# Slicing of the first group moved among the experts, and one gelu bank of each unit split by GpSimd

### What is the reference?

```python
x = x + gnn0(layernorm(x), adj)
x = x + ffn0(layernorm(x))       # gelu(x @ W1[e] + b1[e]) @ W2[e] + b2[e], nine experts, exact gelu
x = x + gnn1(layernorm(x), adj)
# last part, on layernorm(x):
fx = x @ W_fx.T + b_fx                                      # eight heads of 64
sw = softmax((xm @ W_slice.T + b_slice) / temp, axis=-1)    # 64 slices for each head
st = einsum('bhnc,bhng->bhgc', fx, sw) / (sw.sum(2) + 1e-05)[..., None]
ot = hydra(st)                   # in-projection, conv, silu, scans both ways, gate, norm, out-projection
out = einsum('bhgc,bhng->bhnc', ot, sw) @ out_w.T + out_b
```

### What does the change do?

The slicing of group 0 moves from the second block into the first, in among the last experts of group 1. It gets buffers and PSUM banks of its own there (logits and the transposed weights in bank 6, values and the transposed states in bank 7, the sums in both). ScalarE makes one gelu instead of two of the first bank of each unit, in f32 into SBUF, and GpSimd makes its high and low part. GpSimd also makes both parts of the transposed slice states, from an f32 copy of ScalarE. The output weights (P6) are loaded, scaled and split in the second block. All order lists are new; the second attention of group 1 still lies mostly in the second block.

```diff
 FIRST_ORDER = {
...
-        Y-4 H-6 Y-5 H-7 Y-6 H-8 Y-7 H-0' Y-8 A18' H-1' Y-0' H-2' A19' Y-1' C3 H-3' C4 H-4' Y-2' H-5' Y-3' C6 Y-4'
-        C8 H-6' Y-5' H-7' Y-6' H-8' Y-7' C12 Y-8'""",
...
+        H-6 Y-4 Y-5 H-7 Y-6 H-8 Y-7 H-0' Y-8 A18' H-1' Y-0' H-2' A19' C3 H-3' Y-1' H-4' C4 C6 Y-2' C8 H-5' Y-3'
+        H-6' C12 Y-4' Fa-0 Y-5' Fa-1 H-7' Fb-0 Y-6' Ft-0 Fc-0 H-8' Fb-1 Ft-1 Fc-1 Fa-2 Y-7' Fa-3 Fb-2 Y-8' Fc-2
+        Ft-2 Fb-3 Fc-3 C3' Ft-3""",
...
+        C7 C8 H-5' P5-2 P4-0 C12 H-6' Fa-0 Fe-0 Fa-1 Fe-1 H-7' Ft-0 Fc-0 H-8' Ft-1 Fc-1 Fe-2 Fa-2 Fa-3 Fe-3 P5-3
+        Fc-2 Ft-2 Fc-3 C3' Ft-3""",
...
-    "gpsimd": """P1-0 P1-1 K0 P1-2 A1-0 A1-1 P1-3 P1-4 W-0 P0-0 A12-0 A12-1 A1' W-1 V-0 V-1 P1-5 W-2 W-3 W-4 W-5 A12' P6-0
-        W-6 W-7 W-8 P5-0 P5-1 P0-1 P0-2 C1 P6-1 P5-2 P4-0 C10 P5-3 P6-2 Z0 P6-3""",
+    "gpsimd": """P1-0 P1-1 K0 P1-2 A1-0 A1-1 P1-3 P1-4 W-0 P0-0 A12-0 A12-1 A1' W-1 L-0 P1-5 W-2 V-0 L-1 V-1 W-3 W-4 L-2
+        L-3 W-5 L-4 A12' W-6 W-7 L-5 L-6 W-8 P5-0 L-7 P0-1 L-8 L-0' L-1' C1 L-2' L-3' P5-1 P0-2 L-4' L-5' C10
+        P4-0 L-6' Fe-0 Fe-1 L-7' L-8' Fc-0 P5-2 Fc-1 Fe-2 Fe-3 P5-3 Fc-2 C1' Fc-3""",
...
+def slicing_tensor(pe, m):
+    f, v = m.f, m.v
+
+    def early(g, t):
+        return not g and t % 2 == 0
+
+    def Fa(g, t):
+        T = TPG * g + t
+
+        pe.wait_ge(v.xlo, g + 1)
+        if not T:
+            pe.wait_ge(m.w.weff, 3)
+            pe.wait_ge(m.w.wfx_lo, 1)
+        if early(g, t):
+            after(pe, f.swp, T)
+        else:
+            after(pe, f.em, T)
+        three(pe, m.bank[LOGITS[g]][:], m.h3hi[:, tok(T)], m.h3lo[:, tok(T)], m.weff_hi[:], m.weff_lo[:], True,
+              True).then_inc(f.lg_ps, 1)
+
+        if early(g, t) or t == 0:
+            after(pe, f.UT_out, T)
+        elif not g or t < 3:
+            pe.wait_ge(f.fx, T)
+        else:
+            pe.wait_ge(f.UT_out, T - 2)
+        three(pe, m.bank[VALUES[g]][:], m.h3hi[:, tok(T)], m.h3lo[:, tok(T)], m.wfx_hi[:], m.wfx_lo[:], True,
+              True).then_inc(f.fx_ps, 1)
+
...
+def slicing_gpsimd(pool, m):
+    f = m.f
+
+    def Fe(g, t):
+        T = TPG * g + t
+        pool.wait_ge(f.rden, T + 1)
+        after(pool, f.swT_ps, T - 1)
+        pool.tensor_tensor(m.sw[t % 2][:], by_head(m.em[t % 2][:]), spread(m.rden[t % 2][:]),
+                           ALU.mult).then_inc(f.sw, 1)
+
+    def Fc(g, t):
+        T = TPG * g + t
+        pool.wait_ge(f.UT_out, T + 1)
+        pool.tensor_copy(m.UT_hi[g][:, :, tok(t)], m.UT_wide[:]).then_inc(f.UT_hi, 1)
+        pool.wait_ge(f.UT_hi, T + 1)
+        pool.tensor_tensor(m.UT_lo[g][:, :, tok(t)], m.UT_wide[:], m.UT_hi[g][:, :, tok(t)],
+                           ALU.subtract).then_inc(f.UT_lo, 1)
+
...
+            def L(g, e):
+                unit = E9 * g + e
+                after(pool, u.y_ps, unit - 2)
+                pool.wait_ge(c.gelu, FFC * unit + 1)
+                pool.tensor_copy(m.g_hi[e % 3][:, 0, :], m.g_wide[:]).then_inc(p.pool_hi, 1)
+                pool.wait_ge(p.pool_hi, unit + 1)
+                pool.tensor_tensor(m.g_lo[e % 3][:, 0, :], m.g_wide[:], m.g_hi[e % 3][:, 0, :],
+                                   ALU.subtract).then_inc(p.pool_lo, 1)
...
-                    after(pe, p.lo, FFC * (unit - 1) + k + 1)
+                    if unit and k == 0:
+                        pe.wait_ge(c.gelu, FFC * (unit - 1) + 1)
+                    elif unit:
+                        pe.wait_ge(p.lo, LOWS * (unit - 1) + k)
...
-                after(pe, p.lo, FFC * unit + FFC)
+                pe.wait_ge(p.lo, LOWS * unit + LOWS)
+                pe.wait_ge(p.pool_lo, unit + 1)
...
             def H(g, e):
                 unit = E9 * g + e
                 after(act, u.y_ps, unit - 2)
+                after(act, p.pool_lo, unit)
                 for k in range(FFC):
                     after(act, c.hidden_ps, FFC * unit + k + 1)
                     bias = m.b1[:, e * FFC + k:e * FFC + k + 1]
+                    if k == 0:
+                        act.activation(m.g_wide[:], psH[0][:], ACT.Gelu, bias=bias).then_inc(c.gelu, 1)
+                        continue
                     act.activation(m.g_hi[e % 3][:, k, :], psH[k][:], ACT.Gelu, bias=bias)
                     act.activation(psH[k][:], psH[k][:], ACT.Gelu, bias=bias).then_inc(c.gelu, 1)
...
-                for k in range(FFC):
-                    after(dve, c.gelu, FFC * unit + k + 1)
+                for k in range(1, FFC):
+                    dve.wait_ge(c.gelu, FFC * unit + k + 1)
...
-                dve.wait_ge(s.UT_hi, T + 1)
-                dve.tensor_tensor(m.UT_lo[g % 2][:, :, tok(t)], b_fx[:].rearrange("p (k c) -> p k c", c=P),
-                                  m.UT_hi[g % 2][:, :, tok(t)], ALU.subtract).then_inc(s.UT_lo, 1)
...
 LAST_ORDER = {
...
-    "tensor": """Fa-0 Fa-1 Fa-2 Fb-0 C3' Fb-1 C4' Fc-0 Ft-0 C6' Fa-3 Ft-1 Fc-1 Fb-2 C8' Ft-2
-        Fb-3 Fc-2 Ft-3 C12' Fc-3 Fa-0' DT Fa-1' X-0 X-1 Fb-0' X-2 Fa-2' Fb-1' Fc-0'
...
+    "tensor": """C4' DT X-0 C6' C8' X-1 X-2 C12' Fa-0' X-3 Fa-1' X-4 Fb-0' DA Fa-2' Fb-1' Fc-0' Sm-0 Sx-0 Sx-1 Fa-3' Sx-2
+        Sx-3 Ft-0' Sm-1 Fc-1' Ft-1' Z-0 Z-1 Sm-2 Fb-2' Sb-0 Z-2 Ft-2' Sc-0 Fc-2' Fb-3' Sm-3 Sb-1 Fc-3' Z-3 Sc-1
...
-    "vector": """C0' C1' Fa-0 C2' Fa-1 Fe-0 Fe-1 Fa-2 Fb-0 Fe-2 Fb-1 C5' Fc-0 Fa-3 C7' Fe-3 Fb-2 Fc-1 C9' C10' Fb-3 C11'
-        Fc-2 C12' Fc-3 Fa-0' DT Fa-1' D1 Fe-0' Fe-1' X-0 D2 Fb-0' X-1 Fa-2' Fb-1' X-2 D3 Fe-2' Fc-0' X-3 X-4
...
+    "vector": """C5' DT D1 C7' X-0 C9' C10' C11' X-1 C12' D2 Fa-0' X-2 Fa-1' Fe-0' D3 X-3 Fe-1' Fb-0' X-4 Fa-2' Sm-0 Fb-1'
...
+    "scalar": """DT C6' C7' X-0 C8' Xs-0 P6-0 X-1 C12' X-2 Xs-1 Fa-0' De Fe-0' X-3 P6-1 Fe-1' Xs-2 Fa-1' X-4 Xs-3 Fa-2' DA
...
+            def P6(_g, k):
+                act.wait_ge(m.wo_in[k % 2], 16 * (k // 2) + 16)
+                act.activation(m.wo_stage[k % 2][:], m.wo_stage[k % 2][:], ACT.Copy,
+                               scale=m.norm_w[:, k:k + 1]).then_inc(w.scaled, 1)
+                act.wait_ge(w.scaled, k + 1)
+                act.copy(m.wo_hi[:, k, :], m.wo_stage[k % 2][:]).then_inc(w.wo_hi, 1)
...
-        m.c_bank = [m.bank[7]] * (GROUPS - 1) + [m.bank[6]]
+        m.c_bank = [m.bank[7]] * (GROUPS - 1) + [m.bank[0]]
```

More of the change, by code:

```diff
@@ L103 @@
+    "sync": """K0 W-0 K5 K2 K1 W-1 K3 W-2 P0-0 W-3 W-4 W-5 W-6 P5-0 W-7 P1-0 W-8 P5-1 P5-2 P5-3 Z0""",
 }
@@ L244, in C3 @@
         after(pe, v.xlo, g)
-        if not last_group(g):
+        if last_group(g):
+            pe.wait_ge(m.gelu, FFC * E9 * GROUPS)
+        else:
             after(pe, m.b.biased, g + 2)
@@ new lines, in slicing_tensor, with Fb, Ft @@
+def slicing_tensor(pe, m):
[18 more added lines that the diff above has]
+            pe.wait_ge(f.fx, T)
+        else:
+            pe.wait_ge(f.UT_out, T - 2)
+        three(pe, m.bank[VALUES[g]][:], m.h3hi[:, tok(T)], m.h3lo[:, tok(T)], m.wfx_hi[:], m.wfx_lo[:], True,
+              True).then_inc(f.fx_ps, 1)
+    def Fb(g, t):
+        T = TPG * g + t
+        pe.wait_ge(f.sw, T + 1)
+        pe.wait_ge(f.fx, T + 1)
+        if early(g, t):
+            pe.wait_ge(f.em, T + 2)
+            pe.wait_ge(f.fx, T + 2)
+        elif not g:
+            pe.wait_ge(f.swp, T)
+            pe.wait_ge(f.UT_out, T)
+        elif t == 1:
+            pe.wait_ge(f.U, T)
+        else:
+            pe.wait_ge(f.swp, T)
+        for h in range(HEADS):
+            for b in range(2):
+                rows = half_rows(b)
+                last = pe.matmul(m.bank[SUMS[g] + h // 4][rows, (h % 4) * HPW:(h % 4 + 1) * HPW], m.sw[t % 2][rows, h, :],
+                                 m.fx[t % 2][rows, h, :], start=True, stop=True)
+        last.then_inc(f.st_ps, 1)
+    def Fc(g, t):
+        T = TPG * g + t
+        pe.wait_ge(f.U, T + 1)
+        if g and t < 2:
+            pe.wait_ge(f.fx, T + 3)
+        elif g:
+            pe.wait_ge(f.UT_out, T)
+        for k in range(KT):
+            last = pe.transpose(m.bank[VALUES[g]][:, k * P:(k + 1) * P], m.U[t % 2][:, k * P:(k + 1) * P], m.ident[:])
+        last.then_inc(f.UT_ps, 1)
+    def Ft(g, t):
+        T = TPG * g + t
+        pe.wait_ge(f.U, T + 1)
+        if g and t == 0:
+            pe.wait_ge(f.U, T + 2)
+        elif g and t == 1:
+            pe.wait_ge(f.swp, T)
+        for k in range(KT):
+            last = pe.transpose(m.bank[SUMS[g]][:, k * P:(k + 1) * P],
+                                m.sw[t % 2][:, 2 * k:2 * k + 2, :].rearrange("p h g -> p (h g)"), m.ident[:])
+        last.then_inc(f.swT_ps, 1)
+    return dict(Fa=Fa, Fb=Fb, Fc=Fc, Ft=Ft)
@@ new lines, in slicing_scalar, with Fa, Fc, Ft @@
+def slicing_scalar(act, m):
+    f = m.f
+    def Fa(g, t):
+        T = TPG * g + t
+        act.wait_ge(f.fx_ps, T + 1)
+        after(act, f.st_ps, T - 1)
+        act.copy(m.fx[t % 2][:, :, 0:HP], by_head(m.bank[VALUES[g]])).then_inc(f.fx, 1)
+    def Fe(g, t):
+        T = TPG * g + t
+        act.wait_ge(f.em, T + 1)
```

(49 more changed lines are left out.)

350 lines of the change are left out of this document (144 added, 206 removed).

### Where does the old version spend its time?

One profiled execution on the slowest core, in us unless ns is written; L12 is line 12 of the kernel. 1 busy time (PEld: TensorE's weight loads), 2 busy tenths in 40 slices (PEclk: granted clock), 3 DMA queues, 4 the chain that ended last, 5 costly groups with the idle time before them and its releaser, 6 DMA issues. The chain is left out here.

```text
span 297.9 us, 7366 instructions; the slowest of 8 cores (294.7 to 297.9 us)
## 1 busy us (share of the span) xinstructions
PE 269.7 (91%) x2809; PEld 178.8 (60%) x2809; DVE 237.4 (80%) x599; ACT 200.8 (67%) x363; POOL 111.8 (38%) x127
## 2 busy tenths in 40 slices
PE   8987877989999999995886899999789999998995
PEld 3543665668677487773365455666545567756564
DVE  6799989979898677985878799869979978688720
ACT  2559899999999999994366566881334953233341
POOL 7339253416701003333452020841751645272400
PEclk9999999999999999999699999999999999999999
DMA  5884728002310002000002102083600017240020
GB/s 114 198 256 128 196 73 222 1 2 57 97 46 2 2 2 73 0 2 0 2 11 63 37 4 51 7 130 48 144 2 18 3 32 168 64 124 2 3 56 24
DMA packets 18587, 18.36 MB, mean 62 GB/s; under 512 B 11868, under 2 KB 14199, under 8 KB 18552
## 3 DMA queue, kind: packets, MB, share of 16 engines
q1 hardware_dynamic: 18552, 17.90, 25.1%
HBM read 14.94 MB, written 0.59 MB: 52 GB/s over the span
## 5 line engine op out<-in xcount | busy, mean ns | idle before, releaser
L824 DVE TENSOR_TENSOR g_lo<-banks,g_hi 128x512 bf16<-128x512 f32 x72 | 46.7, 684 | 10.3 <-ACT banks L718 10.0
L717 ACT ACTIVATE g_hi<-banks,b 128x512 bf16<-128x512 f32 x72 | 53.3, 741 | 1.3 <-PE banks L591 1.0
L718 ACT ACTIVATE banks<-banks,b 128x512 f32<-128x512 f32 x72 | 51.7, 718 | 0.0
L604 PE MATMUL banks<-w_hi,g_hi 128*128 128x128 bf16 x288 | 49.2, 219 | 1.5 <-DVE X L840 0.9
L606 PE MATMUL banks<-w_hi,g_lo 128*128 128x128 bf16 x288 | 49.2, 219 | 0.0
L605 PE MATMUL banks<-w_lo,g_hi 128*128 128x128 bf16 x288 | 49.2, 219 | 0.0
L589 PE MATMUL banks<-h2hi,w_hi 128*128 128x512 bf16 x72 | 27.3, 380 | 5.4 <-DVE g_lo L824 5.4
L604 PEld LDWEIGHTS banks<-w_hi,g_hi 128*128 128x128 bf16 x288 | 28.2, 98 | 3.9 <-issue 1.7
L605 PEld LDWEIGHTS banks<-w_lo,g_hi 128*128 128x128 bf16 x288 | 28.2, 98 | 1.3
L606 PEld LDWEIGHTS banks<-w_hi,g_lo 128*128 128x128 bf16 x288 | 28.2, 98 | 0.0
L591 PE MATMUL banks<-h2hi,w_lo 128*128 128x512 bf16 x72 | 27.3, 379 | 0.0
(11 more groups left out here) (299 smaller groups left out, 704.3 us busy)
## 6 DMA issues: line engine op xcount, KB each, us to landing
dA_rows<-dA_dram SPq DMA_DIRECT2D x16, 256.0 KB, 4.7
w_stage<-in_experts SPq DMA_DIRECT2D x7, 512.0 KB, 5.6
inw_stage<-in_in_wT SPq DMA_DIRECT2D x4, 584.0 KB, 6.0
swT<-swp SPq DMA_DIRECT2D x32, 64.0 KB, 2.3
w_stage<-in_experts SPq DMA_DIRECT2D x4, 256.0 KB, 5.6
wo_stage<-in_hy_outT SPq DMA_DIRECT2D x4, 256.0 KB, 4.6
out_x<-X SPq DMA_DIRECT2D x8, 64.0 KB, 1.7
X<-in_x SPq DMA_DIRECT2D x2, 128.0 KB, 2.4
```

Of the source, the lines that this page charges most:

```text
L604: pe.matmul(out, m.g_hi[e % 3][:, k, tok(t)], m.w_hi[:, e, d], start=(k == 0), stop=False)
L717: act.activation(m.g_hi[e % 3][:, k, :], psH[k][:], ACT.Gelu, bias=bias)
L718: act.activation(psH[k][:], psH[k][:], ACT.Gelu, bias=bias).then_inc(c.gelu, 1)
L824: dve.tensor_tensor(m.g_lo[e % 3][:, k, :], psH[k][:], m.g_hi[e % 3][:, k, :], ALU.subtract).then_inc(p.lo, 1)
```

### How fast was the old version?

| What | Value |
|---|---|
| Median of 3 runs (lowest to highest) | 298.35 us (298.2 to 299.69) |
| The profiled execution's own time | 299.62 us |
| Its span, slowest core (all cores) | 297.9 us (294.7 to 297.9) |
| TensorE busy | 269.7 us, 91% |
| VectorE busy | 237.4 us, 80% |
| ScalarE busy | 200.8 us, 67% |
| GpSimd busy | 111.8 us, 38% |

### What happened to the run time?

New time over old: 1.019, so slower.

The changed kernel took 305.03 us (median; 303.23 to 319.99) against 298.58 us for the kernel before on the same chip: a ratio of 1.019, with a 95% interval of 1.0114 to 1.0266. The forecast was 289.4 us. The profiled execution took 303.78 us; its slowest core has a span of 302.1 us (before: 297.9 us), so the two traces differ by 4.2 us. One of the four executions, that of 319.99 us, was a slow one, with two cores of one die at a granted clock of 0.89 and spans of 318.3 and 316.9 us: the ratio and its interval leave it out, while the median has it in. The kernels of the experiments ran on two chips, so they are compared by their ratios to the kernel before on the same chip: a difference of two ratios is given in us of its 298.6, and the change by itself costs 0.019 of that, 5.7 us.

The account below looks back on a forecast made before the run. Gain bounded by idle time and clock: 8.9 us idle, some 2 us low clock, perhaps 4 us waits, 15 us in all. With 9 us taken as won, 298.35 - 9 = 289.4 us, range 282.5 to 297.

Parts of the forecast that it names:

- 9 of 15 us of idle time, waits and low clock are won: From the experts through the block change: 8.9 us idle, some 2 us low clock, perhaps 4 us waits; 9 us taken.
- The term of 8.9 us of idle time around the block change and the second attention: From 125 to 166 us TensorE is idle 8.9 of 41 us, 3.3 us of it in the change of blocks.
- The term of 2 us for the low clock: From 140 to 145 us the granted clock is 0.54; some 2 us were counted as winnable.
- The term of 4 us from the waits for VectorE's low parts: Among the experts TensorE waits 5.4 us for VectorE's low parts after the gelus; perhaps 4 us were counted as winnable.
- the waits that the prediction named for the last experts' slicing without a price: Among the last experts: the moved slicing will bring waits and table loads of its own; no size given.
- The expert stretch grows by most of what the stretch behind it loses: In the experts: the slicing's products only move, TensorE's work is not less; no size in us given.
- The relief of ScalarE and VectorE pays for the slicing among the experts: Among the experts: 18 gelus (13.3 us) off ScalarE and 18 subtractions (12.3 us) off VectorE pay for the added slicing.
- The block change costs about 3 us: Between first and second block: the change of blocks stays, at about 3 us.
- The output weights fall where ScalarE has room: In the second block: the output weights, now there, fall where ScalarE has room; no size given.
- GpSimd, and the other side: In 18 expert units, ScalarE waiting on GpSimd's single f32 buffer costs 1 us each: 301 us; chance of slower 0.13.
- the hole: The weak place behind the experts, 125 to 166 us: TensorE busy 32.14 of 41 us, idle 8.9 us.

### Why was the prediction wrong?

The forecast was 289.4 us with 78 chances in 100 of a faster kernel; the kernel takes 305.03 us, 1.9% more than before. The main cause: the move won back only 3.1 us of TensorE's idle time where the forecast looked for most of its gain, behind the experts, and won nothing of the clock, while new idle time came in elsewhere. TensorE's own work did not shrink. By the stages of the two slowest cores, whose spans are 297.9 and 302.1 us, its idle time changed so:

- in the stretch of the second attention, from the beginning of the second block to the first slicing of group 1: 5.8 us before, 2.7 us after;
- from the fifteenth of the eighteen units to the end of the last expert sum, where the slicing of group 0 now stands: 1.9 and 3.4 us;
- in the change of blocks: 2.1 and 3.6 us;
- from the slicing of group 1 to the end: 7.5 and 9.9 us;
- ahead of the fifteenth unit, before any moved slicing: 10.9 and 12.9 us.

Less 3.1 and plus 7.3 us are the 4.2 us between the spans. The medians of the eight cores agree on the four stages behind the fifteenth unit (less 4.0, plus 1.0, plus 1.5, plus 2.3 us) and not on the one ahead of it (11.2 and 11.1 us), which is a matter of the core. In the median the idle time is the same in both kernels, 28.3 and 28.4 us, and the kernel is longer since TensorE is busy 271.0 instead of 268.4 us, at a granted clock of 0.982 instead of 0.989. As an estimate from these figures, the clock is worth 0.007 of 300 us, 2 us, of the difference. So what was hoped for from idle time cancelled out, and what was hoped for from the clock turned into a loss. The stages are measured; which part of the change makes each loss was not taken apart.

Step by step:

- **9 of 15 us of idle time, waits and low clock are won.** This is the step that failed, in all three of its terms. The term of 8.9 us of idle time around the block change and the second attention gave 3.1 us on the slowest core. The term of 2 us for the low clock gave nothing: the stretch at 0.54 from 140 to 145 us is gone, but 0.83 is granted from 160 to 170 us and 0.66 from 210 to 220 us, and the slowest core's mean falls from 0.988 to 0.977. The term of 4 us from the waits for VectorE's low parts gave 1.3 us (5.4 to 4.1). Against them stand the waits that the prediction named for the last experts' slicing without a price. From 112 to 160 us TensorE waits 4.9 us in five places for VectorE's and ScalarE's steps of that slicing.
- **The expert stretch grows by most of what the stretch behind it loses.** This held, and more than that. The stage from the fifteenth unit to the last expert sum grew by 16.2 us, 14.7 of them busy time of TensorE. The first block grew by 19.8 us (the second block begins at 139.8 us before, at 159.6 us after) and the second shrank by 15.6 us. The first slicing of group 1 begins 11.0 us later than before, its first scan 6.4 us later. What group 0 gains does not reach the end: its first scan comes 2.4 us earlier.
- **The relief of ScalarE and VectorE pays for the slicing among the experts.** This was not shown either way. With two gelus of every bank again, and the rest of the change kept, the kernel is 13.0 us slower than the changed one; undone in the kernel that also has group 1's slice states back on ScalarE and VectorE, 11.7 us. That is near the 13.3 us of gelus, but by luck: on the second pair, 9.3 us of the delay are there at the fifteenth unit, ahead of all moved slicing. The opposite edit does the same. One gelu of the first bank put alone on the kernel before brings the fifteenth unit from 113.1 to 122.1 us, and 310.65 us in all against 297.94 on its chip. Each hand-made set of lists loses 9 us among the experts when its own way of making the gelus is exchanged. In the changed kernel itself the relief changes nothing ahead of the slicing: from 60 to 100 us ScalarE's busy time falls from 39.81 to 34.06 us, TensorE's stays at 39.06 and 38.42 us, and the fifteenth unit comes at 112.3 us instead of 113.1.
- **The block change costs about 3 us.** From the end of the last expert sum to the beginning of the second block it is 2.1 us before and 6.5 us after, since the last slicing products and transposes of group 0 now stand in between; 3.6 us of the 6.5 are idle. With tiles 2 and 3 of group 0 sliced behind the block change, that gap is 0.3 us, and the kernel still takes 311.39 us: TensorE is then idle for 11.9 us up to the slicing of group 1, which begins 39.9 us behind the block change instead of 19.5. The gap alone is not the loss. Nor does the second attention stand idle for lack of that slicing beside it: in the kernel before, TensorE is idle 5.8 of 28.3 us with that slicing beside it; with none of it there, after, 2.7 of 19.5 us, with half of it 11.9 of 39.9 us, and with all of it, in the changed kernel with only the move undone, 9.1 of 34.4 us.
- **The output weights fall where ScalarE has room.** In time this held: moved alone in the kernel before, they give 299.39 us, a ratio of 1.002 (0.9994 to 1.0046).
- **GpSimd, and the other side.** The route feared was ScalarE waiting 1 us in each unit for the single f32 buffer, with 301 us. The kernel did end on that side, by another route. ScalarE waits 2.6 us for that buffer in all, GpSimd takes 622 ns for the copy and 1181 ns for the subtraction, and keeps up. What GpSimd's new work does cost is longer operations on VectorE, a term that the forecast had left out. 17.3 us were taken from VectorE (11.9 us of gelu low parts, 5.4 us of slice-state low parts), and its busy time fell by 5.7 us. From 196 to 224 us three of each of the two scans and of the product K take 3 x (2.107 + 1.709 + 1.212) = 15.1 us instead of 3 x (1.730 + 1.334 + 0.692) = 11.3 us, and TensorE waits 3.6 us for K instead of 0.8 from group 1's slicing to the end. With group 1's slice states taken off GpSimd again the kernel takes 302.64 us, 2.2 us less by the ratios, whose intervals overlap (1.0065 to 1.0165 and 1.0114 to 1.0266). The F scan stayed long there, so this bounds one part of GpSimd's work and doesn't clear the rest.

With everything but the move in, the kernel takes 317.27 us, so the move with its order gives back 13.6 us of a loss that the other parts make in those lists. By difference, the rest of that loss (the first block ends 5.3 us later than before, the second block lasts 12.5 us longer) would lie with GpSimd's slice states in the old order and with the lists themselves, but no run had them alone.

What stays open: 1.15%, 3.4 us, remain when group 1's slice states are put back, and no run tells the move, its orders, the gelu split and group 0's slice states on GpSimd apart in them. Three operations set one place later in VectorE's list were worth 9.9 us, more than the 5.7 us that are to be explained, so an order tuned anew for each part, which wasn't tried, could shift every one of these differences.

### What carries over to other kernels?

Work moved into a full stretch lengthens it by its own size: here by 16.2 us, with 14.7 us of TensorE's work, though ScalarE and VectorE beside it had been relieved. Idle time around a hole is not won by taking work out of the stretch behind it alone. Price the waits that the moved work brings along, and the clock, in the same sum. Follow idle time by stages of the work and not by fixed times, and on all cores: a window of fixed times showed the hole unchanged here, at 9.6 and 9.5 us from 130 to 180 us, when the stage it was thought to be had less of it than before. Undoing a part in the changed kernel prices it with lists made for it, and adding it alone to the old kernel prices it with lists made without it. Where the two disagree in sign, as here, what is measured is the fit of the lists.

### What did the runs show of the hardware?

**ScalarE's activations overlap.** In the timeline of after (start, length):

```profile
136.72 0.75 ACT L926 ACTIVATE g_hi<-banks,b 128x512 bf16<-128x512 f32 x1
137.29 0.73 ACT L927 ACTIVATE banks<-banks,b 128x512 f32<-128x512 f32 x1
```

The first of two gelus of 128x512 is reported at 750 ns, but the second starts 570 ns after it, and the four gelus behind these follow at the same distance. As an estimate from this distance, eighteen fewer give back 18 x 0.57 = 10.3 us of ScalarE's time, and not 18 x 0.741 = 13.3 us. A group's busy sum overstates what leaving it out brings.

**VectorE and GpSimd slow each other on operands in SBUF.** With GpSimd busier, VectorE's B scan took 2107 ns instead of 1730 and K 1212 ns instead of 692, while its subtractions with one operand in PSUM stayed as they were (681 and 684 ns). GpSimd's subtraction of 128x512 took 1181 ns among the experts and 1792 ns beside the scans. The Trainium skill, "GPSIMD Engine Reference", section "8. Key points", says that GpSimd shares its SBUF interfaces with VectorE and that the contention is with VectorE instructions in a two-port mode or with two SBUF inputs. The scans and K have two inputs in SBUF, and the trace agrees. Over all eight of each the growth is smaller than in the 28 us above, 3.2 us in all (12.0 + 11.0 + 7.0 us before, 12.3 + 12.4 + 8.5 us after), so these operations are only a part of the 11.6 us by which VectorE's relief fell short. The Trainium skill, "SBUF — State Buffer", section "SBUF: two separate sides", calls the shared pair "an **exclusive lock**, not a bandwidth split", so that the later of two such instructions waits for the whole of the other. The single B scans agree with it. Before, one with GpSimd at rest, and one that starts while a product of GpSimd runs:

```profile
206.39 1.20 DVE L1689 TENSOR_TENSOR_SCAN B<-dA_rows,delta 128x512 f32<-128x512 f32 x1
```

```profile
216.72 1.58 POOL L1549 TENSOR_TENSOR xd<-xtok,fd 128x512 f32<-128x512 f32 x1
217.39 2.00 DVE L1689 TENSOR_TENSOR_SCAN B<-dA_rows,delta 128x512 f32<-128x512 f32 x1
```

After, one that starts while GpSimd subtracts:

```profile
208.11 1.95 POOL L531 TENSOR_TENSOR UT_lo<-z_c,UT_hi 128x512 bf16<-128x512 f32 x1
209.04 2.11 DVE L1745 TENSOR_TENSOR_SCAN B<-dA_rows,delta 128x512 f32<-128x512 f32 x1
```

The second ends 1.09 us behind GpSimd's product, the third 1.09 us behind its subtraction, as if each ran its length only when GpSimd had ended. Over the eight cores of both traces, 48 B scans meet no operation of GpSimd and take 1.19 to 1.20 us; 32 start inside one of its operations of 128x1, and take 1.19 us; 48 start inside one of 128x512 with two inputs, take 1.99 to 2.11 us, and every one ends 1.08 us behind it. So the mean of 1730 ns before is one short scan and two long ones, and the 2107 ns after are three long ones. What lengthens VectorE's scan is which operation of GpSimd it meets, and not how busy GpSimd is.

**The granted clock fell in a new place.** In the window of after:

```profile
210.00:220.00 10.00, 7.19 (x74) 4.79 (x72) 9.29 (x15) 3.24 (x7) 6.24 (x7) 0.66 0.20 52
```

VectorE is busy 9.29 of 10 us and TensorE 7.19, at a granted clock of 0.66, between the lower level of 1.2 GHz and the full 2.4 GHz. In the kernel before, the clock is 1.00 over the whole of 180 to 230 us, on all eight cores; after, it is 0.93 to 0.97 there on seven of them. The busy shares alone don't tell the two apart: in the kernel before the same window has TensorE busy 6.99 us and VectorE 9.31 us, at 1.00.
